# Four self attention heads per exponential, row-quarter pairs of quantised heads, and a new order of steps

### What is the reference?

```python
# blocks L0, L1: self attention, then cross attention to 77 context rows, then a feed forward layer
scores = jnp.einsum('bhqd,bhkd->bhqk', Q, K) / math.sqrt(dk)
probs = jax.nn.softmax(scores, axis=-1)
attn = jnp.einsum('bhqk,bhkd->bhqd', probs, V)
# block L2: cross attention only.  Block L3: both attentions on quantised values
sim = jnp.einsum('bhid,bhjd->bhij', _fq(q, dq, 128.0, 8), _fq(k, dk, 128.0, 8)) * SCALE
attn = jax.nn.softmax(sim, axis=-1)
out = jnp.einsum('bhij,bhjd->bhid', _fq(attn, dw, 0.0, 8), _fq(v, dv, 128.0, 8))
```

### What does the change do?

`score_t` computes four heads in one step, into a bank pair from three (2-3, 0-1, 6-7), alternating between the two halves of 64 rows; `exp` reads the pair in one 1024-wide activation. `int_score` pairs two heads from different quarters of 32 rows, and `int_times_v` collects them by turns. The planner takes the steps in a fixed order from a table, in place of weights and leads; waits are added that hold for any such order.

```diff
-         "pairs": PAIR_BANKS, "second": SECOND_BANKS, ...
+         "pairs": PAIR_BANKS, "any pairs": SECOND_BANKS[:1] + PAIR_BANKS, "second": SECOND_BANKS, ...
+def int_place(n, e):
+    turn, half = divmod(n, PAIR)
+    g = PAIR * half + (turn + e) % PAIR
+    return g, (g + turn) % GROUP
...
-CHOICE = 0.05
-LEAD = {('load', 2): -46.5, ('load', 3): -49.0, ...
+ORDER = {
+    "load": (214, 257, 225, 93, 383, 427, 298, 110, 616),
...
-                t, x = max(((t, x) for t, x in times if t <= soon), key=lambda c: (c[1].weight + lead(c[1]), -c[0]))
+    for x in sorted(p.steps, key=lambda x: x.place):
+        t = earliest(x)
...
-                exps = []
-                for e in range(2):
-                    before = add("tensor", "score_t", a, s, g, kt, e, after=[shifted[g], before])
-                    exps.append(add("scalar", "exp", a, s, g, kt, e, after=[before, *exps]))
-                x = add("tensor", "times_v", a, s, g, kt, after=exps + [values[a, kt // TILES], x])
+                before = add("tensor", "score_t", a, s, g, kt, after=[shifted[g], before])
+                y = add("scalar", "exp", a, s, g, kt, after=[before])
+                x = add("tensor", "times_v", a, s, g, kt, after=[y, values[a, kt // TILES], x])
...
-        return "second", key, ("exp", key)
+        return "any pairs", key, ("exp", key)
...
                         for b in range(PAIR):
-                            h = GROUP * g + 2 * b + e
-                            i = nc.tensor.matmul(bank((kind, args))[:, S * b:S * b + S],
-                                                 terms(a, "k", h, ROWS)[:, 128 * kt:128 * kt + 128],
-                                                 terms(a, "q", h, ROWS)[:, S * s:S * s + S], start=True, stop=True)
+                            for e in range(PAIR):
+                                h = GROUP * g + PAIR * b + e
+                                i = nc.tensor.matmul(banks[:, p.place[kind, args] + e, S * b:S * b + S],
+                                                     terms(a, "k", h, ROWS)[:, 128 * kt:128 * kt + 128],
+                                                     terms(a, "q", h, ROWS)[:, S * s:S * s + S], start=True, stop=True)
...
+                            g, j = int_place(n, e)
+                            r = slice(32 * g, 32 * g + 32)
                             i = nc.tensor.matmul(banks[:, p.place[kind, args] + e, :],
-                                                 QM[r, j + e, 128 * u:128 * u + 128], parts[r, :, 5, :],
-                                                 start=True, stop=True)
+                                                 QM[r, j, 128 * u:128 * u + 128], parts[r, :, 5, :],
+                                                 start=True, stop=True, tile_position=(32 * g, 0))
...
-                        nc.scalar.activation(P[:, p.place["probs", (a, s, g, kt)], SEQ * e:SEQ * e + SEQ],
-                                             bank(("score_t", args)), ACT.Exp, scale=SCALE[a]).then_inc(*mark("exp", args))
+                        nc.scalar.activation(P[:, p.place["probs", args], :].rearrange("p (e q) -> p e q", e=PAIR),
+                                             banks[:, place:place + PAIR, :], ACT.Exp, scale=SCALE[a]).then_inc(*mark("exp", args))
...
                     elif kind == "gate":
                         f, s, c = args
                         act.wait_ge(*at("gate", args))
+                        act.wait_ge(*at("projected", (LAST_KEPT[f], s)))
```

More of the change, by code:

```diff
@@ L97 @@
 KEPT = ("L0s", "L0c", "L3s", "L3c",)
+AFTER_KEPT = {"L0c": "L0s", "L3c": "L3s"}
+LAST_KEPT = {"L0": "L0c", "L3": "L3c"}
 FOLDED = {"L0c": "L0n2", "L1c": "L1n1", "L2c": "L1n3"}
@@ L125 @@
 RINGS = {"dense": DENSE_BANKS, "first": DENSE_BANKS + SECOND_BANKS + PV_BANKS, "spread pairs": SPREAD_BANKS, "late": DENSE_BANKS + SECOND_BANKS,
-         "pairs": PAIR_BANKS, "second": SECOND_BANKS, "last": LAST_BANKS, "pv0": PV_BANKS[:1], "pv1": PV_BANKS[1:]}
+         "pairs": PAIR_BANKS, "any pairs": SECOND_BANKS[:1] + PAIR_BANKS, "second": SECOND_BANKS, "last": LAST_BANKS, "pv0": PV_BANKS[:1], "pv1": PV_BANKS[1:]}
 def dense(kind, name):
@@ L163, in __init__ @@
         self.done = None
-        self.weight = self.before = self.behind = 0.0
+        self.place = 0
+        self.before = self.behind = 0.0
 TAKES = {
-    "tensor": {"to_v": 0.445, "down": 0.435, "project": 0.435, "project_n": 0.435, "center_vectors": 0.2, "turn_max": 0.23, "spread": 0.655, "score": 0.22, "score_t": 0.22,
+    "tensor": {"to_v": 0.445, "down": 0.435, "project": 0.435, "project_n": 0.435, "center_vectors": 0.2, "turn_max": 0.23, "spread": 0.655, "score": 0.22, "score_t": 0.32,
                "times_v": 0.47, "x_score": 0.56, "turn_x": 0.44, "context_k": 0.18, "context_v": 0.22, "fold_bias": 0.2,
-               "int_score": 0.43, "turn_probs": 0.45, "int_times_v": 0.42, "cross_score": 0.14,
+               "int_score": 0.25, "turn_probs": 0.45, "int_times_v": 0.42, "cross_score": 0.14,
                "turn_cross": 0.45, "cross_times_v": 0.14},
@@ L185 @@
 TABLE_LOAD = 1.3
-CHOICE = 0.05
-LEAD = {('load', 2): -46.5, ('load', 3): -49.0, ('load', 5): 122.6, ('load', 6): -69.5, ('load', 7): 4.3,
-        ('load', 8): 310.9, ('load', 9): -41.6, ('load', 10): 20.3, ('identity',): 10.2, ('center_vectors',): -230.7,
-        ('vectors_centred',): -48.1, ('weight_mean', 'L1s'): -424.7, ('weight_centred', 'L1s'): -38.6,
[120 rows of a table removed]
-        ('store', 0, ('x_add', ('L3', 0))): 50.3, ('center', 'L3n2', 1): -71.3, ('project_n', 'L3s', 1): -208.2,
[10 rows of a table removed]
-        ('ff_add', 'L3', 1): 37.3, ('store', 1, ('x_add', ('L3', 1))): 23.2}
+ORDER = {
+    "load": (214, 257, 225, 93, 383, 427, 298, 110, 616),
+    "identity": (32,),
+    "center_vectors": (14,),
+    "vectors_centred": (15,),
+    "weight_mean": (448, 398, 389, 495, 216, 288, 391, 388),
+    "weight_centred": (555, 661, 751, 599, 220, 290, 1012, 820),
+    "fold_bias": (49, 50, 47, 51, 52, 54),
+    "fold_weight": (219, 451, 594),
+    "center": (0, 2, 248, 382, 326, 412, 697, 808, 835, 950, 983, 766, 875, 902, 982, 1000, 1148, 1284, 1241, 1318),
+    "square": (1, 3, 265, 396, 334, 444, 714, 812, 847, 970, 988, 786, 881, 911, 990, 1001, 1159, 1287, 1243, 1320),
+    "variance": (4, 7, 272, 403, 337, 445, 718, 813, 852, 971, 989, 787, 882, 914, 993, 1003, 1165, 1288, 1244, 1323),
+    "rstd": (5, 8, 274, 407, 338, 446, 719, 818, 853, 977, 991, 792, 884, 917, 994, 1006, 1166, 1289, 1245, 1333),
+    "normalise": (6, 9, 411, 454, 741, 819, 916, 981, 992, 859, 892, 974, 995, 1008, 1175, 1297, 1247, 1334),
+    "to_q": (16, 24, 275, 341, 488, 504, 729, 854, 996, 794, 918, 1187, 1250),
+    "to_k": (10, 20, 474, 489, 1002, 1009),
+    "part_hi": (17, 11, 25, 21, 490, 483, 505, 492),
+    "part_rest": (22, 13, 30, 28, 491, 484, 510, 493),
+    "part_mid": (23, 18, 35, 29, 496, 485, 511, 498),
+    "part_lo": (43, 26, 40, 34, 500, 487, 514, 501),
+    "spread": (27, 68, 80, 105, 36, 41, 66, 86, 494, 506, 529, 538, 508, 520, 534, 552),
+    "spread_k": (31, 38, 85, 99, 46, 65, 67, 81, 497, 499, 530, 533, 509, 515, 537, 535),
+    "spread_q": (72, 79, 106, 122, 55, 64, 100, 87, 507, 524, 542, 539, 521, 522, 595, 559),
+    "to_v": (19, 33, 502, 512, 1004, 1014),
+    "values": (42, 39, 503, 513, 1011, 1015),
+    "context_k": (90, 91, 59, 60, 73, 74, 421),
+    "context_v": (53, 57, 37, 45, 44, 48, 433, 435),
+    "context_integers": (460,),
+    "mask_k": (779,),
+    "context_blocks": (188, 84, 749),
+    "clear_values": (12,),
+    "score": (75, 82, 92, 95, 107, 109, 119, 124, 133, 137, 144, 148, 156, 168, 172, 176, 56, 61, 63, 69, 164, 186, 196, 200,
+        208, 222, 224, 232, 239, 250, 260, 269, 516, 517, 523, 525, 531, 540, 545, 546, 553, 558, 568, 572, 580, 587, 591, 596,
+        603, 611, 617, 624, 629, 638, 642, 651, 658, 668, 671, 680, 685, 694, 705, 712),
+    "row_max": (76, 83, 94, 96, 108, 113, 120, 125, 134, 138, 145, 149, 158, 171, 174, 177, 58, 62, 70, 71, 165, 191, 197, 201,
+        211, 226, 227, 233, 249, 253, 261, 270, 518, 519, 526, 527, 532, 541, 547, 548, 554, 560, 569, 574, 582, 588, 597, 598,
+        604, 613, 618, 625, 630, 641, 643, 654, 660, 669, 679, 684, 686, 698, 706, 713),
+    "max_hi": (97, 126, 150, 187, 77, 203, 245, 271, 528, 549, 579, 610, 634, 655, 695, 724),
+    "max_mid": (98, 128, 151, 189, 78, 204, 246, 273, 536, 556, 581, 612, 637, 659, 696, 726),
+    "turn_max": (116, 141, 160, 193, 88, 217, 247, 285, 543, 565, 583, 622, 646, 663, 699, 731),
+    "q_max": (117, 142, 161, 195, 89, 218, 251, 286, 544, 567, 584, 623, 647, 664, 700, 732),
+    "score_t": (127, 130, 135, 143, 152, 154, 159, 166, 173, 181, 183, 190, 198, 206, 207, 215, 101, 102, 111, 118, 228, 234,
+        235, 240, 256, 267, 276, 280, 293, 300, 307, 308, 550, 557, 563, 570, 575, 577, 586, 592, 602, 608, 609, 621, 627, 633,
+        636, 648, 652, 653, 666, 672, 673, 678, 688, 692, 707, 716, 721, 722, 736, 737, 745, 753),
```

(153 more changed lines are left out.)

30 lines of the change are left out of this document (16 added, 14 removed), and 133 rows, old and new, of tables (LEAD, ORDER).

### What did one profiled run look like?

One profiled execution on the slowest core, in us unless ns is written; L12 is line 12 of the kernel. 1 busy time (PEld: TensorE's weight loads), 2 busy tenths in 40 slices (PEclk: granted clock), 3 DMA queues, 4 the chain that ended last, 5 costly groups with the idle time before them and its releaser, 6 DMA issues.

```text
span 324.7 us, 7753 instructions; the slowest of 8 cores (323.4 to 324.7 us)
## 1 busy us (share of the span) xinstructions
PE 304.4 (94%) x2736; PEld 198.5 (61%) x2736; DVE 256.4 (79%) x527; ACT 236.0 (73%) x510; POOL 69.3 (21%) x116
## 2 busy tenths in 40 slices
PE   8899999999999998999999999999998899988986
PEld 7765333455677776544344666676677675756776
DVE  2789999988877687999987895574739788998763
ACT  3786687688378778478799548676771689998685
POOL 9190002230003000000000000000000457666240
PEclk9999999999999999999999999999999899999999
DMA  5980000000000000000000000000000000000000
GB/s 124 243 284 11 3 2 0 2 2 0 2 2 3 0 2 2 0 2 3 3 0 2 2 0 2 1 2 0 2 1 0 2 2 1 2 2 1 3 2 16
DMA packets 3252, 5.95 MB, mean 18 GB/s; under 512 B 784, under 2 KB 1936, under 8 KB 3216
## 3 DMA queue, kind: packets, MB, share of 16 engines
q1 hardware_dynamic: 3216, 5.46, 6.0%
HBM read 5.33 MB, written 0.13 MB: 17 GB/s over the span
## 4 chain that ended last, share of the span: by engine, by line
PE 52%; DVE 37%; issue 6%; ACT 4%; POOL 0%; DVEq 0%; POOLq 0%
DVE neg_max L1803 18%; PE banks L1265 7%; PE banks L1384 6%; PE banks L1176 5%; PE banks L1273 5%; PE banks L1252 4%; PE banks L1305 4%; PE banks L1409 3%; PE banks L1368 2%; DVE L0s_terms L1817 2%; PE banks L1199 2%; PE banks L1208 2%; PE banks L1218 2%; DVE neg_max L1900 2%; PE banks L1346 2%
## 5 line engine op out<-in xcount | busy, mean ns | idle before, releaser
L1545 ACT ACTIVATE probs<-banks 128x512 f32<-128x512 f32 x128 | 69.7, 594 | 21.8 <-PE banks L1368 20.7
L1803 DVE TENSOR_REDUCE neg_max<-banks 128x2 f32<-128x1024 f32 x64 | 74.9, 1216 | 4.3 <-PE banks L1332 4.3
L1176 PE MATMUL banks<-mean_weights 128*128 128x128 f32 x314 | 50.1, 294 | 1.9 <-POOL complement L1078 1.2
L1176 PEld LDWEIGHTS banks<-mean_weights 128*128 128x128 f32 x314 | 42.7, 200 | 10.1 <-issue 6.6
L1129 POOL TENSOR_TENSOR hidden<-hidden,out_sums 128x256 f32<-128x256 f32 x10 | 7.3, 728 | 156.6 <-ACT out_sums L1558 156.6
L1384 PE MATMUL banks<-probs,v_ones 128*32 128x256 f32 x512 | 39.4, 390 | 0.0
L1586 ACT ACTIVATE probs<-banks,neg_max_scaled,quant_scalars 128x512 f32<-128x512 f32 x32 | 24.6, 777 | 7.5 <-POOL neg_max_scaled L1144 7.4
L1265 PE MATMUL banks<-identity,cross_scores 128*77 128x128 f32 x144 | 25.3, 279 | 0.2
L1151 POOL TENSOR_SCALAR probs<-probs,prob_reciprocals 128x512 f32<-128x512 f32 x32 | 21.9, 696 | 8.3 <-DVE prob_reciprocals L1908 8.0
L1707 DVE TENSOR_REDUCE neg_max<-banks 128x8 f32<-128x616 f32 x24 | 19.0, 792 | 3.7 <-PE banks L1252 3.6
L1265 PEld LDWEIGHTS banks<-identity,cross_scores 128*77 128x77 f32 x144 | 17.8, 147 | 6.5 <-issue 2.1
(11 more groups left out here) (178 smaller groups left out, 628.0 us busy)
## 6 DMA issues: line engine op xcount, KB each, us to landing
weights<-weights_in SPq DMA_DIRECT2D x3, 512.0 KB, 13.2
weights<-weights_in SPq DMA_DIRECT2D x3, 256.0 KB, 10.0
weights<-weights_in SPq DMA_DIRECT2D x1, 704.0 KB, 8.6
weights<-weights_in SPq DMA_DIRECT2D x1, 448.0 KB, 11.3
weights<-weights_in SPq DMA_DIRECT2D x2, 192.0 KB, 8.7
term_rows<-term_rows_in SPq DMA_DIRECT2D x4, 96.0 KB, 4.4
weights<-weights_in SPq DMA_DIRECT2D x1, 320.0 KB, 13.4
x<-x_t SPq DMA_DIRECT2D x2, 128.0 KB, 2.6
```

Source lines behind the costliest of these rows:

```text
L1176: nc.tensor.matmul(banks[:, place, 0:128], mean_w[:, :], mean_w[:, :], start=True, stop=True)
L1545: nc.scalar.activation(P[:, p.place["probs", (a, s, g, kt)], SEQ * e:SEQ * e + SEQ], bank(("score_t", args)), ACT.Exp, scale=SCALE[a]).the ...
L1803: nc.vector.tensor_reduce(nmax[:, ATTENTIONS.index(a), s, u, h:h + PAIR], banks[:, place:place + PAIR, :], AX.X, ALU.max, negate=True).the ...
```

### What were the times without the change?

| | |
|---|---|
| time, median of 3 (lowest to highest) | 326.56 us (326.5 to 327.76) |
| profiled execution, its span | 324.7 us |
| TensorE busy | 304.4 us, 94% |
| VectorE busy | 256.4 us, 79% |
| ScalarE busy | 236.0 us, 73% |
| GpSimd busy | 69.3 us, 21% |
| chain that ended last | PE 52%, DVE 37%, issue 6%, ACT 4% |
| the same, costliest lines | row maxima L1803 18%, L1265 7%, L1384 6%, fillers L1176 5% |

### Faster or slower?

The edit saved 2.6% of the run time.

The changed kernel takes 317.62 us (median of 4 runs) against 326.53 us in the same session: ratio 0.974, 95% interval 0.971 to 0.977, 8.9 us less by the medians and 8.5 us by the ratio. Medians are over all runs of a kernel and ratios only over those in which no die was slowed by a lower granted clock, so what a change is worth is read from the ratios.

The account below looks back on a forecast made before the run. The prediction took VectorE to bound both self attention stretches, and TensorE and VectorE to share the quantised stage more evenly. Its terms gave 326.5 - 1 - 1.5 - 3.5 = 320.5 us, range 314 to 327 us.

Parts of the forecast that it names:

- 1 us for the wide exponential: Self attention: at most 11 us of ScalarE saved, a third expected, on the path only near the stretches' ends: 1 us.
- 1.5 us for the quantised pairs: Quantised stage: score products hold 5.0 us of the chain; running two at once saves at best 2.5 us, taken as 1.5.
- 3.5 us for the order: Whole kernel: the new order returns idle time, from 19 us of issue and 16 us of fillers in the chain: 3.5 us.
- VectorE sets the pace of both self attention stretches, so what the scores save is mostly off the path, 1 us: Both self attention stretches: VectorE's row maxima lead the chain, so ScalarE and TensorE savings there bring only 1 us.
- If pairs of banks are shared with the row maxima, they can be held up: Self attention, counter-case: 64 steps each hold VectorE up 0.05 us, 3.2 us, order gives nothing: 329 us; slower, chance 0.14.

### Why was the prediction right on the time and wrong on the self attention?

The time was forecast as 6 us less (320.5 us) and came out 8.9 us less, 317.62 us: faster, inside the range of 314 to 327 us. Its terms were 1 us for the wide exponential, 1.5 us for the quantised pairs and 3.5 us for the order, and none for TensorE's products of the transposed scores. By the ratios of the runs the first two are worth some 0.7 and 2.3 us, and the order together with the four score products 5.5 us. That the sum came near is in part luck: the 3.5 us were read from idle time and fillers, and what they had to cover was partly something else.

**Main cause.** The largest part comes from a new order of steps in which the four transposed score products of every step stand together. With the narrow exponentials, the halves not alternating and the quantised pairs of before, but this order and these fours, the kernel took 0.983 of the time of the kernel before (0.980 to 0.987), 5.5 of the 8.5 us by the ratios. The new quantised pairs brought it to 0.976. By place, on cores at a granted clock of 1.00, the 9.8 us between the spans have two parts:

- In the two self attention stretches, 4.1 us. The transposed scores held TensorE 29.7 us before and 22.4 us after, counted from the start of each group to what came next; before, 30 of the 64 steps had their two halves apart. When 50 steps were torn in two in the new order, and nothing else of the order, banks or fillers changed, the two stretches took 5.0 and 6.0 us longer and the kernel 326.69 us (ratio 1.002) instead of 318.23 us (0.976), 8.4 us more. The torn kernel holds TensorE 34.0 us, longer than the kernel before, so these 8.4 us show that fours matter and are not what the change gained by them: 30 steps at 8.4 / 50 us each give 5 us, an estimate. Tearing also delays the second exponential of a step; that part was not measured by itself.
- Outside them, 5.6 us: the quantised stage went from 45.3 to 41.6 us, 2.4 us of it with the order and 1.3 us with the new pairs, and the time ahead of the first scores from 19.4 to 17.5 us, with the order.

**"VectorE sets the pace of both self attention stretches, so what the scores save is mostly off the path, 1 us": this step failed.** VectorE was busy 49.24 of 50.00 us, and the chain ran along its row maxima, but that alone did not set the end of the stretch. From the first to the last scores of the maxima it took 45.2 us before and 46.0 after in the first stretch, and 41.4 and 46.0 in the second, and yet the stretches as a whole got 2.8 and 1.3 us shorter, because the backlog of TensorE and ScalarE behind the last maximum fell from 12.4 to 8.8 us and from 14.8 to 8.8 us. Tearing the score steps, which gives VectorE nothing more to do, made the maxima themselves take 3 us longer in each stretch. With six weight means, 3.5 us of VectorE's work, moved to behind the first stretch in the old kernel, the time fell by only 0.7 us (ratio 0.998, 0.997 to 0.999). The last maximum did come 1.0 us earlier there, so VectorE had a part in the pace, and not all of it. TensorE was almost as busy as VectorE (47.48 us), and I did not ask what it still owed when VectorE was done.

**"The order gives back 3.5 us of idle time and fillers": too small, and not a saving that simply adds.** Where no transposed score is computed, the order alone gave 4.2 us: 1.8 us ahead of the first scores and 2.4 us in the quantised stage. What it gives in self attention cannot be told from what the fours give. There the order is needed: with all new operations in the old order, one merging of it, the kernel took 339.93 us, 13.3 us more, and the two self attention stretches 6.9 and 6.8 us longer.

**"If pairs of banks are shared with the row maxima, they can be held up": the waits came, though the sharing was not shown to be their cause.** With all new operations in the old order ScalarE's wait for scores was 40.0 us, against 17.9 us in the changed kernel, and VectorE waited 9.2 us for the scores of the maxima, against 4.3 us in the kernel before. The merged score step also stands later there than its first half did, and no run separates the two. The new order mostly avoids the waits (VectorE sat idle before its row maxima for 2.9 us there). I had priced this at 3.2 us; it was far more where the order made no room. The 329 us that I gave for it is not its sum either: 326.5 + 3.2 is 329.7 us with no gain at all, and 327.2 us with the 1 and 1.5 us of the other terms.

**"The quantised pairs give 1.5 us, of at most 2.5": right in kind, and the size depends on the order.** TensorE's time for them fell by 3.2 us (9.4 to 6.2 us). In the old order the kernel gained 0.8 us (325.51 us) and the stage 0.4 us, in the new one 2.3 us by the ratios (0.983 with pairs from one quarter, 0.976 with pairs from two), uncertain by some 1.5 us, and the stage 1.3 us.

**"The wide exponential saves a little, mostly off the path": held as far as it can be resolved.** One of 1024 columns takes 1021 ns, close to the 1011 ns of the row that I went by. With two narrow ones in its place, and the halves not alternating, the kernel took 318.23 us, against 317.62 us in another session; the intervals of the ratios overlap (0.973 to 0.979, and 0.971 to 0.977). The four scores stood together in that run too, so they do not need the wide exponential.

### What carries over to other kernels?

Where a stage keeps two engines busy over 90%, as here, don't take the one that leads the chain of waits for the limit: ask what the other still has to do when it has ended, and price a change on TensorE by how long a set of products holds it, from the start of one group to the start of the next. The busy time of the group fell by 14.5 us here, the time that it held TensorE by 7.3 us. Small products in different row groups are worth issuing back to back: here two and two cost 0.55 us, and four together 0.23 or 0.33 us, by what followed. A merged step wants a bigger buffer at once, so test it in an order made for it and in the old one before you judge it or the order. And before you undo a change to price it, count how often the old kernel did it already: tearing 50 steps where the old kernel had 30 apart priced more than the change. Read such a run stage by stage, since a total equal to the old one can be a loss in one stage and a gain in another.

### What did the runs show of the hardware that was not expected?

- Four products of 256 columns in two row halves took 0.39 to 0.40 us, in the kernel before and after, about as long as two in one half (0.38 us), and the order inside the four did not matter: alternating halves gave 12.2 us for 128 of them, one half after the other 12.2 us too.
- Two 512-wide exponentials back to back end 1.07 to 1.09 us after the start of the first, as the timeline of the kernel before shows, although each is given as 594 ns; the 1024-wide one takes 1.02 us. Of the 0.17 us that the durations promise, 0.06 us is there.

```profile
57.54 1.09 ACT L1545 ACTIVATE probs<-banks 128x512 f32<-128x512 f32 x2 [0.39 <-PE banks L1368]
...
60.10 1.07 ACT L1545 ACTIVATE probs<-banks 128x512 f32<-128x512 f32 x2
```

- The same 128 quantised-stage transposes (L1409 before, L1373 after) held TensorE 20.8 us before and 18.1 us in the new order, also with the old pairs: work that did not change can keep TensorE busy for less time by what stands beside it. Its share in the result was not taken apart.
